# One sequence of 256 head slots without passes, and the first attention's positions converted on ScalarE

## The diff under test

The passes, the loop and the barriers between passes go. All 16 batches are written out as one sequence of 256 head slots, and 19 more slots in which the last batch's rest is done. The side of batch b takes the 16 slots from slot 16(b + 1) + 3 on. What prepared a pass (transposes, layer norm, keys, queries, values) becomes a third generator, "ahead", with tiles of its own and one PSUM bank, of which a slot takes one piece (0 to 2 early in a batch); it prepares the next batch during the slots of this one. Semaphores are not cleared, so their counts go on over the batches. To make room, the ring of transposed probabilities of the later attentions uses tiles of the side, the tile z is dropped (the second scan writes in place over steps, which now has two buffers), and core_scores has three buffers. The whole part of the positions (float32 to int16, with an offset) is computed by ScalarE, after its copy of the slopes of the slot before, instead of by VectorE right after the scan.

```
+LAG = 3
+AHEAD = [1, 0, 0, 1, 2] + [1] * (H - 5)
+G = B * H
+SLOTS = G + H + LAG
+def side_pieces(s):
+    return (PIECES[(s - LAG) % H], FIRST[(s - LAG) % H]) if s >= H + LAG else (0, 0)
+def ahead_pieces(s):
+    return AHEAD[s % H] if s >= 4 and s < G + 4 else 0
...
+def ahead_tensor(nc, k, pe, b):          # likewise on ACT, POOL, DVE
+    bank = k.bank[2]
+    pe.wait_ge(sem["core_loads"], at["core_loads"] + 16 * 2 * NT)
+    transpose_tokens(nc, k, bank, k.core_ctx).then_inc(sem["core_ctxT_psum"], 1)
+    yield
...
 # ScalarE
+    def whole_part(g):
+        act.wait_ge(sem["core_c"], g + 1)
+        if g >= 1:
+            act.wait_ge(sem["core_masks"], g)
+            act.wait_ge(sem["core_rises"], g)
+        nc.scalar.activation(k.shift[:, :, 0:S], k.c[:, :, 0:S], ACT.Identity, bias=k.floor[:])\
+            .then_inc(sem["core_shift"], 1)
+    for s in range(SLOTS):
...
+            gates(s + 1)                  # now ahead of the exponentials
+            keep_scores(s + 1)
...
             nc.scalar.activation(whole(k.slope), k.bank[1][:], ACT.Copy).then_inc(sem["core_slope"], 1)
+        if s + 1 < G:
+            whole_part(s + 1)
+        for _ in range(ahead_pieces(s)):
+            next(ahead, None)
 # VectorE
-        step(nc.vector.tensor_tensor_scan(
+        nc.vector.tensor_tensor_scan(
             k.c[:].rearrange(flat)[:, ::-1], k.gate[:].rearrange(flat)[:, ::-1],
-            k.cap[:].rearrange(flat)[:, ::-1], 0.0, ALU.add, ALU.max))
-        nc.vector.tensor_scalar(k.shift[:, :, 0:S], k.c[:, :, 0:S], FLOOR, None, ALU.add)\
-            .then_inc(sem["core_shift"], 1)
+            k.cap[:].rearrange(flat)[:, ::-1], 0.0, ALU.add, ALU.max).then_inc(sem["core_c"], 1)
+    def rises(g):                         # now behind the masks of its slot
+        dve.wait_ge(sem["core_shift"], g + 1)
...
+        for _ in range(ahead_pieces(s)):
+            next(ahead, None)
 # tiles
-        k.steps = sb("steps", [P, NT, S])
+        k.steps = sb("steps", [P, 2, NT, S])
-        k.core_scores = sb("core_scores", [P, 2, NT, S])
-        k.z = sb("z", [P, 2, NT, S])
+        k.core_scores = sb("core_scores", [P, 3, NT, S])
+        ahead = sb("ahead", [P, 4, NT, S])
-        k.pT += [k.more_pT[:, n] for n in range(RING - 2)]
+        k.pT += [k.norm.xn, k.norm.xT, k.ctxT[:], k.o[:]]
 # the whole
-        run_pass(nc, k, 0, None)
-        with nc.Fori(1, B) as i:
-            run_pass(nc, k, i, i - 1)
-        run_pass(nc, k, None, B - 1)
+        zero(nc, k)
+        all_batches(nc, k)
```

More of the change, by code:

```diff
@@ L13 @@
 from contextlib import ExitStack
+from itertools import chain
 import concourse.bass as bass
@@ L84, with raised_by @@
+def raised_by(b):
+    return {name: b * n for name, n in PER_BATCH.items()}
 class Kernel:
@@ L275, in stack_pair, with copy_stacks @@
     return last
-def copy_stacks(nc, act, m, bank, stack, done, signal):
-    act.wait_ge(done, m + 1)
+def copy_stacks(nc, act, m, bank, stack, done, signal, before):
+    act.wait_ge(done, before + m + 1)
     nc.scalar.activation(stack[:, m::P // HB, :], bank[:].rearrange("p (c s) -> p c s", c=NC), ACT.Copy)\
@@ L319, in heads_to_tokens @@
     return last
-def core_tensor(nc, k, pe, side):
+def ahead_tensor(nc, k, pe, b):
+    at = raised_by(b)
     sem = k.sem
[L338 to L348, removed]
+    bank = k.bank[2]
+    pe.wait_ge(sem["core_loads"], at["core_loads"] + 16 * 2 * NT)
+    if b >= 1:
+        pe.wait_ge(sem["core_v_ready"], b)
+    transpose_tokens(nc, k, bank, k.core_ctx).then_inc(sem["core_ctxT_psum"], 1)
+    yield
+    yield
+    pe.wait_ge(sem["core_ctxT_ready"], at["core_ctxT_ready"] + 1)
+    pe.wait_ge(sem["core_xn_ready"], at["core_xn_ready"] + NT)
+    transpose_tokens(nc, k, bank, k.core_norm.xn).then_inc(sem["core_xT_psum"], 1)
+    yield
+    pe.wait_ge(sem["core_xT_ready"], at["core_xT_ready"] + 1)
+    feature_projection(nc, k.wk_cope, k.core_ctxT, bank).then_inc(sem["core_k_psum"], 1)
+    yield
+    pe.wait_ge(sem["core_k_second"], at["core_k_second"] + NC)
+    feature_projection(nc, k.wq_cope, k.core_norm.xT, bank).then_inc(sem["core_q_psum"], 1)
+    yield
+    pe.wait_ge(sem["core_q_ready"], at["core_q_ready"] + NC)
+    pe.wait_ge(sem["core_q_second"], at["core_q_second"] + NC)
@@ L356, in core_tensor @@
     for m in range(P // HB):
[L357 to L366, removed]
@@ new lines, in ahead_tensor, with core_tensor, raw @@
+        yield
+    pe.wait_ge(sem["core_q_stack"], at["core_q_stack"] + P // HB)
+    token_projection(nc, k.wv_cope, k.core_ctxT, bank).then_inc(sem["core_v_psum"], 1)
+    yield
+def core_tensor(nc, k, pe, side, ahead):
+    sem = k.sem
+    def raw(g):
+        b, h = divmod(g, H)
+        if g >= 1:
+            pe.wait_ge(sem["core_scores_copied"], (NT + 1) * g)
+        if h < HG and h % 2 == 0:
+            pe.wait_ge(sem["core_k_stack"], P // HB * b + h // 2 + 1)
+            pe.wait_ge(sem["core_q_stack"], P // HB * b + h // 2 + 1)
@@ L387, in core_tensor @@
     raw(1)
[L388 to L405, removed]
+    for s in range(SLOTS):
+        pieces, first = side_pieces(s)
+        if 6 <= s < G + 3 and s % 4 == 2:
+            values((s - 6) // 4)
+        for _ in range(first):
+            next(side)
+        g = s - 2
+        if 0 <= g < G:
+            pe.wait_ge(sem["core_exp"], NT * (g + 1))
+            if g >= 1:
+                pe.wait_ge(sem["core_pT_ready"], g)
+            if g >= 4 and g % 4 == 0:
+                pe.wait_ge(sem["core_o_ready"], g // 4)
+            transpose_tokens(nc, k, k.bank[3], k.core_prob).then_inc(sem["core_pT_psum"], 1)
+        if s + 2 < G:
@@ L406, in core_tensor, with ahead_scalar @@
             raw(s + 2)
-        if s + 1 < H:
+        for _ in range(pieces - first):
+            next(side)
+        if s + 1 < G:
             table(s + 1)
-def core_scalar(nc, k, act, side):
+        for _ in range(ahead_pieces(s)):
+            next(ahead, None)
+def ahead_scalar(nc, k, act, b):
+    at = raised_by(b)
     sem = k.sem
[L413 to L419, removed]
+    bank = k.bank[2]
+    act.wait_ge(sem["core_ctxT_psum"], at["core_ctxT_psum"] + 1)
+    nc.scalar.activation(whole(k.core_ctxT), bank[:], ACT.Copy).then_inc(sem["core_ctxT_ready"], 1)
+    yield
+    yield
+    act.wait_ge(sem["core_xT_psum"], at["core_xT_psum"] + 1)
+    nc.scalar.activation(whole(k.core_norm.xT), bank[:], ACT.Copy).then_inc(sem["core_xT_ready"], 1)
+    yield
+    act.wait_ge(sem["core_k_psum"], at["core_k_psum"] + 1)
+    first_part(nc, bank, k.bk_cope, k.core_k_parts, sem["core_k_first"])
+    yield
+    act.wait_ge(sem["core_q_psum"], at["core_q_psum"] + 1)
@@ L420, in core_scalar @@
     for g in range(NC):
-        nc.scalar.activation(k.core_qT[:, g, :], k.bank[3][:, g * S:(g + 1) * S], ACT.Identity,
+        nc.scalar.activation(k.core_qT[:, g, :], bank[:, g * S:(g + 1) * S], ACT.Identity,
                              bias=k.bq_cope[:, g:g + 1]).then_inc(sem["core_q_ready"], 1)
[L423 to L426, removed]
@@ L427, in core_scalar @@
-    act.wait_ge(sem["core_offset_ready"], 1)
-    for m in range(P // HB):
[L429 to L440, removed]
+    first_part(nc, bank, k.bq_cope, k.core_q_parts, sem["core_q_first"])
@@ new lines, in ahead_scalar @@
+    yield
+    act.wait_ge(sem["core_offset_psum"], at["core_offset_psum"] + 1)
+    nc.scalar.activation(k.core_offset[:, b % 2, :], bank[:, 0:NT * H], ACT.Copy)\
+        .then_inc(sem["core_offset_ready"], 1)
+    yield
+    for m in range(P // HB):
+        if b >= 1:
+            act.wait_ge(sem["core_table"], H * (b - 1) + HG + 2 * m + 2)
+        copy_stacks(nc, act, m, bank, k.core_keys, sem["core_k_stack_psum"], sem["core_k_stack"],
+                    at["core_k_stack_psum"])
+        yield
+        copy_stacks(nc, act, m, bank, k.core_queries, sem["core_q_stack_psum"], sem["core_q_stack"],
+                    at["core_q_stack_psum"])
+        yield
@@ L442, in gates, with core_scalar @@
+    yield
+def core_scalar(nc, k, act, side, ahead):
+    sem = k.sem
+    def gates(g):
+        act.wait_ge(sem["core_scores"], g + 1)
+        if g >= 1:
+            act.wait_ge(sem["core_c"], g)
+            act.wait_ge(sem["core_gates"], g)
         gate = k.gate[:, :, 0:S]
@@ L473, in core_scalar @@
-        for _ in range(FIRST[s]):
-            next(side, None)
-        if s + 1 < H:
+        if s + 1 < G:
             gates(s + 1)
             keep_scores(s + 1)
[L478 to L482, removed]
-                .then_inc(sem["core_pT_ready"], 1)
-        for _ in range(PIECES[s] - FIRST[s]):
-            next(side, None)
@@ L486, in core_scalar @@
[L486 to L492, removed]
+        g = s - 2
+        if 0 <= g < G:
+            b, h = divmod(g, H)
+            act.wait_ge(sem["core_z_ready"], NT * (g + 1))
+            if g >= 1:
+                act.wait_ge(sem["core_pT_psum"], g)
+            for t in range(NT):
```

(220 more changed lines are left out.)

389 lines of the change are left out of this document (195 added, 194 removed).

## What the kernel has to compute

```
def cope(query, attn_logits, pos_emb):
    gates = sigmoid(attn_logits)
    pos = flip(cumsum(flip(gates)))                  # over the keys
    pos = minimum(pos, 63)
    logits_int = einsum('bhqd,dn->bhqn', query, pos_emb)
    logits_ceil = take_along_axis(logits_int, ceil(pos))
    logits_floor = take_along_axis(logits_int, floor(pos))
    w = pos - floor(pos)
    return logits_ceil * w + logits_floor * (1 - w)

scores = softmax(logits + cope(Q, logits, pos_emb)); out = scores @ V @ Wo.T + bo

x = x + tanh(g_xattn[0]) * cope_attention(layernorm(x), ctx)
x = x + tanh(g_ffn[0])   * experts(layernorm(x))
x = x + tanh(g_xattn[1]) * cross_attention(layernorm(x), ctx)
x = x + tanh(g_ffn[1])   * gated_attention(layernorm(x))
```

## The kernel as it stood

| | before |
|---|---|
| time, median of 3 runs | 5707.96 us (5701.75 to 5710.91) |
| profiled execution, its own time | 5699.91 us |
| its span | 5698.2 us |
| VectorE (DVE) busy | 4138.4 us (73%), 8874 instructions |
| TensorE (PE) busy | 3375.8 us (59%), 21126 matmuls |
| ScalarE (ACT) busy | 2277.8 us (40%), 5185 instructions |
| GpSimd (POOL) busy | 1398.0 us (25%), 1125 instructions |
| mean granted TensorE clock | 0.721 |
| instructions in all | 64460 |

### One profiled run, no edit

The page is one execution under the profiler, slowest core; times in us unless marked ns, Lnnn a source line. Parts: engine busy times, 40 slices in busy tenths (PEclk is TensorE's granted clock), DMA queues, the critical chain, the costliest instruction groups (busy, mean ns, idle before and its releaser), DMA issues. The chain is left out here.

```text
span 5698.2 us, 64460 instructions
## 1 busy us (share of the span) xinstructions
PE 3375.8 (59%) x21126; PEld 2228.9 (39%) x21126; DVE 4138.4 (73%) x8874; ACT 2277.8 (40%) x5185; POOL 1398.0 (25%) x1125
## 2 busy tenths in 40 slices
PE   3256575655657566565665656556575665756576
PEld 2133352433435334352443534334352443524353
DVE  3878597685967858588585967859588585977853
ACT  2434344343434434344343443434344343443432
POOL 0322223131222312223131321312223131231310
PEclk7567686777768677686776867667786776868776
DMA  3000000000000000000000000000000000000000
GB/s 115 0 8 1 10 1 1 10 1 10 1 8 3 1 10 1 10 1 1 10 1 10 1 1 10 1 10 1 10 1 1 10 1 10 1 1 10 1 6 2
DMA packets 42741, 41.52 MB, mean 7 GB/s; under 512 B 6468, under 2 KB 42342, under 8 KB 42360
## 3 DMA queue, kind: packets, MB, share of 16 engines
q1 hardware_dynamic: 33144, 28.46, 1.7%
q10 hardware_dynamic: 9216, 8.39, 0.5%
HBM read 32.64 MB, written 4.19 MB: 6 GB/s over the span
## 5 line engine op out<-in xcount | busy, mean ns | idle before, releaser
L663 PE MATMUL banks<-xn,w 128*128 128x256 f16 x6912 | 958.4, 305 | 220.1 <-ACT h L734 220.1
L585 DVE COPY_PREDICATED banks<-masks,banks 128x448 f32<-128x448 int16 (+5 forms) x1536 | 1031.2, 671 | 74.9 <-PE banks L381 14.0
L514 POOL TENSOR_TENSOR steps<-slope,rises 128x512 f32<-128x512 f32 x256 | 295.3, 1154 | 2686.3 <-DVE masks L577 2384.5
L663 PEld LDWEIGHTS banks<-xn,w 128*128 128x128 f16 x6912 | 740.8, 109 | 419.3 <-ACT h L734 245.5
L470 ACT ACTIVATE core_prob<-z,negmax 128x256 f32<-128x256 f32 x512 | 255.9, 503 | 570.0 <-DVE negmax L609 569.4
L554 DVE TENSOR_TENSOR_SCAN c<-gate,cap 128x514 f32<-128x514 f32 x256 | 323.6, 1264 | 183.3 <-ACT gate L446 183.3
L521 POOL TENSOR_TENSOR neg_rest<-shift,c 128x512 f32<-128x512 bf16 x256 | 298.3, 1165 | 464.0 <-DVE masks L577 423.3
L676 PE MATMUL banks<-w,a 128*128 128x256 f32 x1152 | 313.6, 421 | 104.2 <-DVE o L838 66.4
L525 POOL TENSOR_TENSOR partial<-partial,core_scores 128x512 f32<-128x512 f32 x256 | 365.9, 1429 | 1.2
L603 DVE TENSOR_TENSOR_SCAN z<-keep,steps 128x512 f32<-128x512 bf16 x256 | 328.8, 1284 | 40.7 <-issue 38.7
L577 DVE TENSOR_SCALAR masks<-shift 128x512 int16<-128x512 int16 x1536 | 335.4, 290 | 7.8
(11 more groups left out here) (254 smaller groups left out, 6846.6 us busy)
## 6 DMA issues: line engine op xcount, KB each, us to landing
stage<-in_L_ffn_w SPq DMA_DIRECT2D x16, 512.0 KB, 5.1
z<-in_ctx ACTq DMA_DIRECT2D x32, 128.0 KB, 2.7
core_pT<-in_x ACTq DMA_DIRECT2D x32, 128.0 KB, 3.0
u<-in_ctx SPq DMA_DIRECT2D x32, 128.0 KB
x<-in_x SPq DMA_DIRECT2D x32, 128.0 KB
out<-x SPq DMA_DIRECT2D x32, 128.0 KB, 1.7
stage<-in_L_ffn_w SPq DMA_DIRECT2D x8, 256.0 KB, 7.1
stage<-in_L_ffn_sw SPq DMA_DIRECT2D x2, 512.0 KB, 4.4
```

The source lines that it names most:

```text
L514: nc.gpsimd.tensor_tensor(k.steps[:], k.slope[:], k.rises[:, h % 2], ALU.mult).then_inc(sem["core_steps"], 1)
L585: move = nc.vector.copy_predicated(tab[:, :, 0:S - b], k.masks[:, n, :, 0:S - b], tab[:, :, b:S])
L663: last = nc.tensor.matmul(k.bank[bank][:, f * S:(f + 1) * S], w[:, e, a, c, par, f * P:(f + 1) * P], k.x_parts[:, b, c, :], start=(n == 0) ...
```

## Measured

The edit saved 5.6% of the run time.

| | before | after |
|---|---|---|
| time, median | 5706.52 us (5701.75 to 5710.91, 4 runs) | 5387.59 us (5382.85 to 5388.0, 4 runs) |
| ratio to before, 95% interval | | 0.9439 (0.9423 to 0.9456) |
| span of the profiled execution | 5698.2 us | 5381.1 us |
| VectorE busy / idle in the span | 4138.4 / 1559.8 us | 3956.2 / 1424.9 us |
| TensorE busy, mean granted clock | 3375.8 us, 0.721 | 3448.0 us, 0.71 |

The kernel is 5.6% faster, where 15% was forecast. The span lost 317 us: 182 us of VectorE's busy time and only 135 us of its idle time. Of the 182 us, 110.5 are the conversion. The other 72 us are no work left out, as the number of VectorE's other instructions is unchanged; no run takes them apart.

What follows compares the result with a forecast made beforehand. VectorE was taken to bound the head slots. A batch of 343.4 us less 46.5, 6.9 and 3 became 287 us; 550 + 15 x 287 = 4855 us, range 4,650 to 5,040 us.

Steps and rivals of the forecast that it cites:

- Inside the head slots VectorE sets the pace: In the loop's head slots, VectorE was taken as the limit: 19.41 of 20 us busy in an FFN stretch.
- 46.5 us a batch come off: Where one pass ends and the next begins, VectorE idles 46.5 of 60 us; spreading that work over slots removes this.
- The conversion leaves VectorE, 6.9 us a batch, and the round trip is hidden: In each head slot, ScalarE converts positions during VectorE's second scan and reductions, saving 0.43 us x 16 = 6.9 us a batch.
- 3 us more come off for waits that neighbouring work fills: In each batch, an estimated 3 us for waits filled by neighbouring work, less the store and reload of x.
- The edges: Outside the 15 batches: about 170 us to the first slot, 165 for 16 slots, 215 for the last rest; 550 us.
- The rival: In each slot, the new wait order and single PSUM bank cost over 3.7 us; about 5,815 us; chance of slower 0.03.

## Review

### Why the prediction was wrong

The forecast was 4,855 us (4,650 to 5,040), and 5387.59 us were measured. The direction held; the gain was 319 us instead of 850. The main cause: the idle time between passes did not go away, it moved. In the slots where the two later attentions run beside a head of the first attention, VectorE waits for the attentions' own chain of products, exponentials, transposes and normalisations on TensorE and ScalarE, and more of that chain now lies in such slots. Per batch 54.2 us of idle time between passes went, and VectorE's idle time in the slots rose from 35.6 to about 77 us, 31 of these 42 us beside the attentions. With half of the attentions' transposed scores and exponentials left out, none of it VectorE's work, 130 us came off. Over the whole run VectorE's idle time fell from 1559.8 to 1424.9 us, by 135 us, where 15 x 46.5 = 697 us had been forecast.

**"Inside the head slots VectorE sets the pace."** This is the step that failed. It was read from one stretch of the experts, 19.41 of 20 us busy, and carried to all slots. In the kernel before, VectorE was busy for 93.81 of 100 us beside the experts, but only for 112.48 of 140 us beside the attentions; after the change it is 75.57 of 80 us and 121.50 of 180 us. With five of the six bit masks left out in each slot, which took 265.5 us off VectorE's busy time, the kernel took 5240.09 us: 147 us came off. Where heads run alone nearly all of it came off (17.8 of 18.3 us), where the later sublayers of the batch before run beside them 7.9 of 16.3 us a batch. With half of the attentions' transposed scores and exponentials left out, which are no work of VectorE, 5257.31 us were measured, 130 us less. A batch is thus bound by both chains in turn, and a sum of VectorE's work alone was too low.

**"46.5 us a batch come off."** With the sequence alone, the conversion left on VectorE, the kernel took 5439.36 us against 5704.77 before: 265 us. A batch took 323.5 us instead of 343.4, so 19.9 us a batch came off, and 33 us were lost outside the 15 batches. The term was mis-sized by 26.6 us a batch, or about 400 us of the 533 missed. At a pass's end the gated attention's last part had drained with nothing beside it: VectorE was busy for 3.94 of 20 us there. That part now takes head slots, and VectorE waits there in the middle of a head. The page on Perfetto Trace Analysis of the Trainium skill, under Optimization Strategy, says that where the most contended engine changes over time, performance may be improved by interleaving those regimes. The runs agree in part: the sequence alone brought 4.6%, and the busier engine's idle time mostly stayed.

**"The conversion leaves VectorE, 6.9 us a batch, and the round trip is hidden."** The conversion of the positions to int16, 110 us of VectorE's work, gave 88 us when it alone was moved on the kernel before (5616.32 us), and 52 us on top of the sequence. In a batch that is 4.6 us and 2.8 us, where 6.9 were forecast. So it gained, but was not hidden in each slot: VectorE waited 147 us for it when it alone was moved on the kernel before, and 469 us in the new kernel. That label is no price. Put back on VectorE, the conversion makes the kernel 52 us slower, and 376 us of waiting stand at the first predicated copy instead. With the conversion and the steps next to it moved ahead of most exponentials, in the two slots of a batch that hold 12 and 11 of them, the wait fell to 200 us, that for the attention's row sums rose from 117 to 380 us, and the time changed by 0.3%. The section Engine vs sequencer instructions of the Trainium skill's page PSUM — Partial Sum Buffer says that the queues of ScalarE, VectorE and GpSimd are strict FIFO. The trace agrees: the conversion began at 2177.12 us, though the scan it reads had ended by 2165.9, behind twelve other activations.

**"3 us more come off for waits that neighbouring work fills."** They did not: the 33.7 us a batch that were missed are 26.6 of the idle time, 4.1 of the conversion and these 3. Dealing the exponentials out over more slots cut the wait for the conversion by 194 us and the time by 0.5%.

**The edges.** 550 us were forecast for all outside the 15 batches, and 361.4 + 209.3 = 570.7 us measured. The first period starts after 19 head slots and not 16; the three slots had been left out, and 361.4 us were measured where 335 were forecast. Of the 533 us missed, 15 x (320.7 - 287) = 505 us lie in the batches.

**The rival**, that the new order of waits and the one bank for what is prepared ahead cost over 3.7 us a slot (by the forecast's own terms (5708 - 4855) / 240 = 3.6 us): the order of waits did not cost that, as the two runs of the conversion show. The single bank was not tried alone; the copy of the first attention's values, core_v, which the bank serves, waits 63 us in all, 19.9 of them before the first slot.

It stays open how the wait beside the attentions divides between the side's arithmetic and its latency, and what the low clock there does. The granted clock was 0.50, the 1.2 GHz level, from 2220 to 2260 us, where TensorE was busy for 9.33 and 12.15 of 20 us, and 1.00 (2.4 GHz) from 2040 to 2080, where it was busy for 17.77 and 17.02. No run changed the clock alone.

### What to carry to other kernels

Before counting an idle stretch as gain, ask what runs in it: a chain that drains alone still needs its length when it is laid beside other work in in-order queues, and it holds that work up wherever one piece waits. Read the busy share of the engine by kind of slot; 94% beside the experts and 80% beside the attentions, both to be read in the kernel before, are two bounds, and the sum must use each. And a wait's label tells where an engine stood, not what it would gain: look whether the total idle time moves when that wait is taken away.

### What the runs showed of the hardware

ScalarE takes longer than VectorE for the same conversion, and longer than for a copy of the same size:

```profile
L543 ACT ACTIVATE shift<-c,floor x256: 726/727/747, 170.8 to 5106.5; 128x512 int16<-128x512 f32 x128
```

```profile
L558 DVE TENSOR_SCALAR shift<-c 128x512 int16<-128x512 f32 x256 | 110.5, 431 | 8.8
```

It took 727 ns where VectorE took 431 (the kernel before), and where ScalarE's copy of 128 x 512 values from PSUM to float32 took 597; the conversion reads SBUF and adds an offset, and no run tells which of these differences costs the time. Moving it was a gain of 1.0% to 1.6% all the same.

One of VectorE's multiplications, over 128 x 512 values, took 692 ns or over twice as long, depending on where it stood. In the new kernel it started at 2218.71 us and took 1.64 us, while GpSimd ran four instructions back to back from 2217.31 to 2223.0; with the exponentials dealt out over more slots it started at 2207.38, when GpSimd had just ended, and took 0.69 us. The two runs show this together; none changes GpSimd's work alone:

```profile
2218.71 1.64 DVE L1205 TENSOR_TENSOR u<-u,rnorm 128x512 f32<-128x512 f32 x1
```

```profile
2207.38 0.69 DVE L1205 TENSOR_TENSOR u<-u,rnorm 128x512 f32<-128x512 f32 x1 [2.58 <-POOL rnorm L902]
```

The kernel after executes 64444 instructions written out, the kernel before 64460 with a loop. The instruction queues moved 4.06 MB where they had moved 4.67 with the loop. No cost of the written-out form is seen here, and no run isolates it.
